# A transformer block kernel: the third down-projection block moved in front of the transposed scores, the fourth between their halves

## The edit

On TensorE alone, in each period but the last two: `down(2)` is issued ahead of the first four `scores_T` and not behind them, and `scores_T` 4 and 5, which were ahead of `down(3)`, are issued behind it with 6 and 7.

```diff
                 down(1)
                 if b is not None:
                     linear_state(b, d, f)
+                down(2)
                 if a is not None:
                     for p in range(4):
                         scores_T(a, b, p)
-                down(2)
-                if a is not None:
-                    scores_T(a, b, 4)
-                    scores_T(a, b, 5)
                 down(3)
                 if a is not None:
-                    scores_T(a, b, 6)
-                    scores_T(a, b, 7)
+                    for p in range(4, PAIRS):
+                        scores_T(a, b, p)
                     for G in range(H // 4):
                         attend(a, b, f, G)
```

## The program it belongs to

```python
qn = _layer_norm(Q, ln_q_g, ln_q_b)
q = (qn @ Wq + bq).reshape(B, Lq, H, DH).transpose(0, 2, 1, 3)
k = (KV @ Wk + bk) ...; v = (KV @ Wv + bv) ...
scores = jnp.einsum('bhqd,bhkd->bhqk', q, k) / jnp.sqrt(jnp.float32(DH))
ctx = jnp.einsum('bhqk,bhkd->bhqd', jax.nn.softmax(scores, axis=-1), v)
x = Q + (ctx.reshape(B, Lq, D) @ Wo + bo)
ff = jax.nn.silu(_layer_norm(x, ln_ff_g, ln_ff_b) @ W1 + b1) @ W2 + b2
x = x + ff
# second layer, query = x, key = value = the context
Q_phi = jax.nn.elu(query); K_phi = jax.nn.elu(key)
KV = jnp.einsum('bnd,bne->bde', K_phi, value)
Z = 1.0 / (jnp.einsum('bnd,bd->bn', Q_phi, K_phi.sum(axis=1)) + ATTN_EPS)
x = query + jnp.einsum('bnd,bde->bne', Q_phi, KV) * Z[..., None]
return (x - mean) * jax.lax.rsqrt(var + LN_EPS) * gamma + beta
```

## Where the time went without the edit

| what | before |
|---|---|
| time, median of 3 (lowest to highest) | 932.34 us (931.25 to 935.21) |
| profiled execution: its time, its span | 930.4 us, 928.6 us |
| granted TensorE clock, mean | 0.984 |
| TensorE busy | 893.5 us (96%) |
| VectorE busy | 673.9 us (73%) |
| ScalarE busy | 578.1 us (62%) |
| GpSimd busy | 557.6 us (60%) |

### Its profile

How to read it: one execution, slowest core, us unless ns; L and a number is a source line. 1 busy time by engine, 2 the same in 40 slices (tenths; PEclk the granted TensorE clock), 3 DMA queues, 4 the chain that set the end, 5 groups by cost and what they waited for, 6 DMA issues and landing times.

```text
span 928.6 us, 21799 instructions
## 1 busy us (share of the span) xinstructions
PE 893.5 (96%) x7646; PEld 817.6 (88%) x7646; DVE 673.9 (73%) x1546; ACT 578.1 (62%) x1259; POOL 557.6 (60%) x911
## 2 busy tenths in 40 slices
PE   5789999999999999999999999999999999999995
PEld 3558999999999999999999999999999999998885
DVE  5566777777777777777777777777777777777755
ACT  3446667666666766666676666667666666666542
POOL 5223366656666675666667566656765656676556
PEclk9699999999999999999999999999999999999998
DMA  6433344433344443334444433444442244443000
GB/s 184 80 52 58 60 80 80 65 64 61 65 69 81 80 64 69 61 62 68 80 81 69 67 61 59 68 80 82 74 66 61 54 69 80 80 76 53 14 13 34
DMA packets 56249, 63.30 MB, mean 68 GB/s; under 512 B 8006, under 2 KB 43595, under 8 KB 56140
## 3 DMA queue, kind: packets, MB, share of 16 engines
q1 hardware_dynamic: 56140, 61.91, 38.3%
HBM read 15.48 MB, written 8.39 MB: 26 GB/s over the span
## 4 chain that ended last, share of the span: by engine, by line
PE 89%; DVE 4%; ACT 2%; issue 2%; POOL 1%; DMA 1%; SPq 1%; POOLq 0%; DVEq 0%; ACTq 0%
PE X L541 19%; PE X L445 18%; PE X L328 17%; PE S L557 7%; PE X L571 6%; PE S L461 6%; PE S L328 5%; PE X L369 5%; PE S L407 3%; PE S L369 2%; PE X L385 1%; DVE neg_max L953 1%; POOL k_stack L1195 1%; PE S L494 1%; DMA q_stack<-q_lo 1%
## 5 line engine op out<-in xcount | busy, mean ns | idle before, releaser
L1247 POOL TENSOR_TENSOR a_lo<-act_f,a_hi 128x512 fp32r<-128x512 f32 x128 | 163.8, 1293 | 176.3 <-ACT a_hi L701 176.3
L830 ACT ACTIVATE probs_all<-S 120x512 f32<-120x512 f32 x256 | 135.2, 602 | 29.8 <-PE S L557 29.8
L445 PE MATMUL X<-hT_lo,w_hi 128*128 128x256 f32 x512 | 148.2, 289 | 0.0
L707 ACT ACTIVATE late<-X 128x512 f32<-128x512 f32 x128 | 75.8, 592 | 112.7 <-PE X L445 112.7
L541 PE MATMUL X<-w_lo,a_hi 128*128 128x256 f32 x512 | 145.2, 284 | 0.0
L445 PE MATMUL X<-hT_hi,w_lo 128*128 128x256 f32 x512 | 143.0, 279 | 0.0
L445 PE MATMUL X<-hT_hi,w_hi 128*128 128x256 f32 x512 | 142.9, 279 | 0.0
L541 PE MATMUL X<-w_hi,a_hi 128*128 128x256 f32 x512 | 142.4, 278 | 0.0
L541 PE MATMUL X<-w_hi,a_lo 128*128 128x256 f32 x512 | 142.4, 278 | 0.0
L953 DVE TENSOR_REDUCE neg_max<-S 128x8 f32<-128x960 f32 x128 | 141.1, 1145 | 0.3 <-PE S L461 0.3
L961 DVE SCALAR_TENSOR_TENSOR act_f<-late,X 128x512 f32<-128x512 f32 x128 | 87.1, 681 | 36.2 <-ACT late L707 36.0
(11 more groups left out here) (174 smaller groups left out, 2414.1 us busy)
## 6 DMA issues: line engine op xcount, KB each, us to landing
q_stack<-q_hi SPq DMA_DIRECT2D x64, 256.0 KB, 5.1
xs<-in_x_dram SPq DMA_DIRECT2D x32, 256.0 KB, 2.7
q_stack<-q_lo SPq DMA_DIRECT2D x32, 256.0 KB, 7.0
out_dram<-x_tiles SPq DMA_DIRECT2D x31, 256.0 KB, 2.1
k_stack<-k_hi SPq DMA_DIRECT2D x128, 60.0 KB, 4.2
cs<-in_ctx_dram SPq DMA_DIRECT2D x32, 120.0 KB, 2.2
k_stack<-k_lo SPq DMA_DIRECT2D x64, 60.0 KB, 4.0
act_f<-in_L_xattn_W_dram SPq DMA_DIRECT2D x1, 1024.0 KB, 8.3
```

The lines of the kernel that those rows point to most:

```text
L445: last = nc.tensor.matmul(o, (w1_hi, w1_lo)[s][:, c, m * P:(m + 1) * P], (hT_hi, hT_lo)[v][:, c], start=(n == 0), stop=(n == len(parts) - 1))
L707: nc.scalar.activation(th[:, u % 2], X[:, 2 + u % 2], ACT.Tanh, scale=0.5).then_inc(th_set, 1)
L830: nc.scalar.activation(probs[:, 2 * p:2 * p + 2], S[0:LK, p % 4].rearrange("k (h q) -> k h q", h=2), ACT.Exp).then_inc(probs_set, 1)
L1247: G.tensor_tensor(a_lo[:, u], act_f[:, u], a_hi[:, u].bitcast(F32), ALU.subtract).then_inc(a_split, 1)
```

## Expected

TensorE was taken to set the time, busy 893.5 of 928.6 us. Losing about 0.5 us per period, 31 times 0.5 = 15.5 us, less what edge idle swallows, gave 947 us, range 936 to 953.

## Timing with the edit

Slower: a run takes 1.6% more time than it did.

| | before | after |
|---|---|---|
| time, median (lowest to highest) | 932.11 us (931.25 to 935.21) | 948.07 us (947.48 to 949.55) |
| profiled execution: its time, its span | 930.4, 928.6 us | 949.55, 947.8 us |
| one period | 26.98 us | 27.52 us |
| granted TensorE clock, mean | 0.984 | 0.979 |

The ratio is 1.0163 (95% interval 1.0146 to 1.018): slower by 16.0 us. One further execution, of the first kernel under Experiments, took 4465 us with its costliest matmuls 3.3 to 3.4 times as long at a recorded clock of 1.00; it stands in no median here, and what slowed it is not known. A period is read from ScalarE's exponentials: before, the last two start at 475.79 and again at 502.77; after, the last four start at 486.47 and again at 513.99. Within both of these periods the granted clock was 1.00, so the 0.54 us between them are not the clock.

The account below looks back on a forecast made before the run.

Parts of the forecast that it names:

- TensorE had nothing to win: Changed stretch on TensorE: almost no idle time there, so no wait to hide and nothing to win by reordering.
- The row of exponentials: ScalarE's eight exponentials after the scores: the last would end at 504.37 instead of 503.86, 0.51 us later.
- ScalarE idle at the start of the row: ScalarE before the exponentials: idle while the first down block of the stretch runs, as the kv_hi copies end at 498.72.
- The path behind it: After the eighth exponential: last attend group waits, and next period's transposes wait on aug copies; TensorE loses about 0.5 us.
- The sum: Whole kernel: about 0.5 us lost in nearly each of 32 periods, 31 times 0.5 = 15.5 us.
- The gap at the period's edge: TensorE at the period's edge: a gap of 0.6 us, read as the wait for x2 and q_phi.
- The way it could have been faster: Period's edge: down(3) ends 0.47 us sooner, winning up to 0.2 us per period, giving 926 us; chance of faster 0.07.
- The late third low part: Third a_lo, before the down blocks: ready by about 497.8, so a small risk of a further wait.

Follow-up runs that it names:

- the first kernel under Experiments: Against the changed kernel: first four score pairs back ahead of the third down block, pairs 4 to 7 still behind the fourth; 945.46 us, ratio 1.0143.

## Afterwards

### Why the prediction was right

The main cause of the loss: the change puts a whole down block between the fourth and the fifth pair of scores, so that ScalarE's last four exponentials run in one row behind it and the last ends 0.55 us later in each period, and TensorE, which had no idle time to spare, waits for it and for q_phi (the queries of the linear attention) behind it. With half of each of those four exponentials left out and TensorE's order that of the change, the kernel took 932.23 us against 932.15 us before: the loss of 16 us was gone. Times "from the zero" below are counted from the start of ScalarE's kv_hi copies, which come right in front of the changed stretch.

- **TensorE had nothing to win.** The prediction said that the reordering hid no wait. No run shows a gain: with short exponentials the changed order ran within 0.1 us of the kernel before, no faster.
- **The row of exponentials.** The prediction put the end of the last exponential 0.51 us later (503.86 to 504.37 on the clock of the trace before). Measured 0.55: the fifth starts 0.45 us behind its scores (513.54 to 513.99), and four take 2.07 us, as four in a row did before.
- **ScalarE idle at the start of the row.** The prediction noted that ScalarE sits idle during the third down block. That happened (1.30 us), but in this order it hardly mattered: with the first four pairs put back ahead of the third block the kernel still took 945.5 us, since ScalarE only idled later (1.56 us in front of the fifth exponential). It is not harmless by itself: with only the third block put ahead, and pairs 4 and 5 left in front of the fourth, the kernel took 949.6 us, as TensorE then waited for the exponentials to leave the banks of these two pairs.
- **The path behind it.** This is the step of the prediction that missed. It named two ways back to TensorE: the last attend group, and the two copies of the attention output (aug), on which the next period's transposes wait. The first was there, a wait of 0.49 us, but only 0.27 us of it was left at the next matmuls. The second was not the one: the aug copies end at 517.53, and the weights for the transposes that need them load at 517.73. What TensorE waited for was q_phi, one step earlier: ScalarE's q_phi exponential, queued behind the eight, and VectorE's last step of it. TensorE's weight loads for the q_phi transposes waited 0.46 us for that step, against 0.19 us before, and the transposes started 0.54 us late.
- **How far the size was luck.** The prediction took the whole 0.51 us over to TensorE. By its own two ways less would have come through: 0.27 us at the attend group, and 0.39 us at the aug copies, which end 7.44 us from the zero before and 7.83 after. 30 x 0.39 is 11.7 us, an estimate, from these two traces, of the most that the loss would be without the q_phi path. The full shift is paid because q_phi stands in the same queue right behind the last exponential.
- **The sum.** 31 times 0.5 us, 15.5 us, against 16.0 measured. Rather it is 30 times 0.54: nothing was swallowed at the period's edge.
- **The gap at the period's edge.** The prediction read 0.6 us there as TensorE's wait for its inputs, x2 and q_phi. Before the change it stands in the weight loads alone, in two parts: 0.41 us in front of the context transposes, in which they waited for nothing that the profile shows, the same after the change, and 0.19 us for q_phi. The matmuls themselves follow each other without a gap there.
- **The way it could have been faster.** The prediction's rival had the sum of the feed-forward part ready sooner and q_phi with it. The first half is true: VectorE started on it 4.04 us from the zero (513.74) and not 4.49 (502.54). It was worth nothing, as VectorE then waited 1.71 us for ScalarE instead of 0.72: the q_phi exponential stands behind the eighth in ScalarE's order, whatever its input does.
- **The late third low part** (a_lo, due when the third block starts) made no wait, as predicted.

### What to carry to other kernels

When one engine is always busy, look at how long another engine's row runs on after the last of its inputs, and at what is queued behind that row. ScalarE was busy only 61% of the time and still set the end: in the changed order its eight exponentials ended 4.88 us after the first pair of scores was issued (511.18 to 516.06), while TensorE was ready for the eighth after 4.44 (515.62). Inputs that are spread (four pairs, a block, two pairs, a block, two pairs) kept that row ahead of its consumer; four pairs behind a whole block did not, and six pairs in a row made TensorE wait for the banks instead. The idle time in front of the weight loads showed both, the chain of waits only the first, and the busy share, 96% on all sides, neither.

### What the runs showed of the hardware that was not expected

- Waiting shows as busy: the 32 attend matmuls of a period took 2.15 us with the wait of 0.49 us inside them and 1.93 us without, and in a period that grew by 0.54 us TensorE's busy time grew by 0.29 us. The wait stood plainly only in the rows of the weight loads.
- Exponentials in a row on 120x512 elements last 0.60 us each by their rows but start 0.49 us apart (eight in 4.03 us). Four in a row took 2.07 us, and four of 120x256 took 1.21 us: half the elements cost somewhat more than half the time.
- Of 0.49 us waited at the last attend group only 0.27 us were left at the next matmuls: its eight weight loads took 0.16 us behind the wait, where 32 in a row without a wait took 1.45 us, 0.36 us for eight.
